# An exact-entmax and latent-attention decoder layer: its attention in four sequences in place of two, and its orders of work drawn up anew

## What was changed

The attention of each tile is split into two sequences of two head pairs (0 and 2 for tile 0, 1 and 3 for tile 1), each with its own semaphores, lower bound and Newton chains on 128x4. The first preparation jobs are x, memory, q, k; x is loaded first, and its turned halves lie in two banks, moved out by ACT and DVE. The load of wq is cut finer. The contexts of the latent attention are made and projected in halves, with the head order of its weights plain. The flag is read into each engine's register as soon as it is there. All orders and the idle matmuls are new. Every stage not shown follows by index: `j` becomes the sequence `n`, and `[:, j, :]` becomes `[:, j, mine]`.

```diff
+HALVES = 2
...
-    jobs = [("mem_t", 0), ("x_t", 0)]
-    for i in range(PAIRS):
+    jobs = [("x_t", 0), ("mem_t", 0), ("q", 0), ("k", 0)]
+    for i in range(1, PAIRS):
         jobs += [("k", i), ("q", i)]
...
+    if JOBS[n][0] == "x_t":
+        return EARLY_BANKS[n % 4], SCORE_BANKS[-1]
...
+        for n in range(TILES * self.halves):
+            threads[str(n)] = self.attention_stages(self.pairs_of(n))
...
-            threads["f"] = {"POOL": ["step_sq"], "DVE": ["worst", "flag"], "PE": ["turn_worst"]}
+            threads["f"] = {"POOL": ["step_sq", "ask"], "DVE": ["worst", "flag", "ask"], "PE": ["turn_worst", "ask"],
+                            "ACT": ["ask"], "SP": ["ask"]}
...
+        many = PAIRS // self.halves
+        return range(many * (n // TILES), many * (n // TILES + 1))
+
+    def heads_of(self, n):
+        ks = self.pairs_of(n)
+        return slice(2 * ks[0], 2 * ks[-1] + 2)
...
-              one("scores_lat"), one("turn_probs", 0, 0), one("turn_probs", 0, 1), one("contexts"), one("project_lat"),
-              one("turn_dense"), one("dense")]
+              one("scores_lat"), one("turn_probs", 0, 0), one("turn_probs", 0, 1), one("contexts", 0, 0),
+              one("contexts", 0, 1), one("project_lat", 0, 0), one("project_lat", 0, 1), one("turn_dense"), one("dense")]
         dve = [one("residual", 0), one("norm", 0), one("queries_out", 0, 1)]
...
-        dve = [("stats_mem", 0, 0, 0), ("hat_mem", 0, 0, 0), ("stats_x", 0, 0, 0), ("hat_x", 0, 0, 0)] + outs[1]
+        dve = [("stats_x", 0, 0, 0), ("stats_mem", 0, 0, 0), ("hat_x", 0, 0, 0), ("hat_mem", 0, 0, 0), ("x_half_out", 0, 0, 0)]
...
-    "SP": "ppppptu",
-    "PE": "ppppppppp0p000ppp1111pppppp00p00000000001111p1111p1111pp000000000000p111111111111000p00000tttt1111t1"
-           "tt1t11uuuututuututuututufuu",
-    "DVE": "pppppppp00000p0010010010000101000010101000010100001010101010p010001111111111111111101110111100000000"
-           "0000000000001001010101000011011010101010101010111111111111111101011010101110000000000000000000000000"
-           "10101010010000111101111111111111111111111111111111tftttttttutuutuuuuutuuttuftuuu",
-    "ACT": "pppppppp0000pp000111pp1000p10100100010110p01p1111000011p1000p100011110101100001011p00p10000111000111"
-           "00110p11110000111000111001111pt1tt11t1t1tuuutuuutuu",
-    "POOL": "pppp0p10101fttuputtuu",
+    "SP": "pppppftu",
+    "PE": "pppppp00pppp2233p1pp1pp222p2202000003p333331p1111p1pp0000002p222223pp33333111111p0p000t2t222tt11t1t1"
+           "tut33u33uutftutuututtuuututuuuuf",
+    "DVE": "ppppppp0000000p00p000223203223202p20203020211221232p323232321103221320120212321232303031301301030101"
+           "0310131313031312312132300101221002102102120120101030230320302032020201020230023013010302203203200131"
+           "3123123123131231231001033130130301310313030121021210101200120120102101202102130230022012010210203020"
+           "212101212112121212112121211311313113131113131311t3333333t333333t3333ftttttuftuutuuuuutuufttutuuu",
+    "ACT": "ppppp00pp02233p2211p223302221323pp2001002332003p330122313110pp2p21133000p0232310220p231320p323301121"
+           "211p122001p003322122p23311t33t11t333t3t3tutuuuuutfuu",
+    "POOL": "ppppp0213023102p31tftuuttuuf",
 }
 
 
...
-    ("u", "project", 0, 1): 93, ("p", "prep", 0, 0): 17, ("p", "prep", 22, 0): 8, ("p", "prep", 17, 0): 5,
-    ("0", "turn", 2, 1): 7, ("p", "prep", 18, 0): 3, ("p", "prep", 24, 0): 9, ("0", "turn", 1, 1): 2,
-    ("p", "prep", 3, 0): 1, ("0", "turn", 2, 0): 6, ("0", "turn", 0, 0): 2, ("1", "xi", 1, 0): 4,
-    ("0", "turn", 1, 0): 11, ("1", "scores", 0, 3): 1, ("1", "scores", 2, 2): 1, ("0", "turn", 1, 2): 2,
-    ("u", "turn_probs", 0, 1): 2, ("t", "project_lat", 0, 0): 1, ("t", "turn_probs", 0, 0): 1,
-    ("t", "project", 0, 1): 2, ("0", "scores", 2, 2): 1, ("0", "scores", 1, 1): 1,
+    ("p", "prep", 0, 0): 14, ("p", "prep", 14, 0): 34, ("2", "turn", 0, 2): 10, ("p", "prep", 24, 0): 4,
+    ("p", "prep", 20, 0): 4, ("p", "prep", 1, 0): 3, ("1", "scores", 0, 0): 2,
...
+        def ask(eng, name):
+
+            asked[name] = eng.alloc_register("general_asked")
+            eng.wait_ge(flag_step, 7)
+            eng.reg_load(asked[name], flag[0:1, 0:1])
...
+                    ins_ = nc.scalar.activation(x_t[:, 0, :], halves(prep_banks(n)[0])[:, 0, :], ACT.Identity,
+                                                scale=g_col[:, 0:1], bias=b_col[:, 0:1])
...
+                        sp.dma_start(x[:, :, :], ins["x"]).then_inc(ld_x, 16)
                         sp.dma_start(mem[:, :, :], ins["mem"]).then_inc(ld_mem, 16)
                         sp.dma_start(consts[:, :], ins["consts"]).then_inc(ld_consts, 16)
-                        sp.dma_start(x[:, :, :], ins["x"]).then_inc(ld_x, 16)
+                        sp.dma_start(wq[:, 0:1, :, :], ins["wq"][:, 0:1, :, :]).then_inc(ld_wq[0], 16)
                         sp.dma_start(wk[:, first], ins["wk"][:, first]).then_inc(ld_wk[0], 16)
-                        sp.dma_start(wq[:, 0:1, :, :], ins["wq"][:, 0:1, :, :]).then_inc(ld_wq[0], 16)
                         sp.dma_start(wk[:, rest], ins["wk"][:, rest]).then_inc(ld_wk[1], 16)
-                        sp.dma_start(wq[:, 1:PAIRS, :, :], ins["wq"][:, 1:PAIRS, :, :]).then_inc(ld_wq[1], 16)
+                        sp.dma_start(wq[:, 1:2, :, :], ins["wq"][:, 1:2, :, :]).then_inc(ld_wq[1], 16)
+                        sp.dma_start(wq[:, 2:PAIRS, :, :], ins["wq"][:, 2:PAIRS, :, :]).then_inc(ld_wq[2], 16)
                         sp.dma_start(wv[:, :], ins["wv"]).then_inc(ld_wv, 16)
...
                         if k == 0:
-                            nc.vector.scalar_tensor_tensor(sq_mean[:, j, :], mean, float(MEM), mean, ALU.mult,
+                            nc.vector.scalar_tensor_tensor(sq_mean[:, j, mine], mean, float(MEM), mean, ALU.mult,
                                                            ALU.mult)._wait_ge(
-                                                               w.moments_ready[j], s * evals + e + 1).then_inc(made, 1)
+                                                               w.moments_ready[n], s * evals + e + 1).then_inc(made, 1)
...
+                        nc.vector.tensor_scalar(x_t[:, 1, :], halves(prep_banks(at)[1])[:, 0, :], g_col[:, 1:2], b_col[:, 1:2],
+                                                ALU.mult, ALU.add)._wait_ge(prep_filled, at + 1).then_inc(x_half, 1)
...
-                        for side in range(2):
-                            for b in range(2):
-                                at = slice(XD * b, XD * (b + 1))
-                                for odd in range(2):
-                                    head, to = (slice(XD * n, XD * (n + 1)) for n in (odd, side))
-                                    ins_ = matmul(chunks(j)[to, 4 * odd:4 * odd + 4, at], kv_diag[head, j, b, head],
-                                                  probs_t[j][head, 4 * side:4 * side + 4, at], start=True, stop=True)
-                                    if (b, odd) == (0, 0):
-                                        ins_._wait_ge(*lat_there(j, "probs_out", side))
+                        bank_free(LATENT_BANKS[j][q], c, what)
+                        keep_warm(LATENT_BANKS[j][q], c, what)
+                        half = slice(4 * q, 4 * q + 4)
+                        for b in range(2):
+                            at = slice(XD * b, XD * (b + 1))
+                            for odd in range(2):
+                                head = slice(XD * odd, XD * (odd + 1))
+                                ins_ = matmul(chunks(j)[head, half, at], kv_diag[head, j, b, head],
+                                              probs_t[j][head, half, at], start=True, stop=True)
+                                if (b, odd) == (0, 0):
+                                    ins_._wait_ge(*lat_there(j, "probs_out", q))
                     elif stage == "project_lat":
-                        bank_free(one, c, what)
-                        if plan.fast:
-                            emptied_of(pe, "b", 3)
...
-        def both_paths(eng, n):
+        fast_plan = Plan(True, TURNS)
+        fast = programs(fast_plan, Signals(sem, "", fast_plan))
+        general_plan = Plan(False)
+        general = programs(general_plan, Signals(sem, "general_", general_plan))
+
+        def both_paths(eng, name, n):
 
             fast[n](eng)
-            asked = eng.alloc_register("general_asked")
-            eng.wait_ge(flag_step, 7)
-            eng.reg_load(asked, flag[0:1, 0:1])
-            with eng.If_ne(asked, 0):
...
```

More of the change, by code:

```diff
@@ L108, in __init__ @@
         self.evals = EVALS if fast else GENERAL_EVALS
+        self.halves = HALVES if fast else 1
         self.dve_resid = [x for x in DVE_RESID if fast]
@@ L239, with __init__, per_thread @@
 class Signals:
-    def __init__(self, sem, prefix):
+    def __init__(self, sem, prefix, plan):
         def per_tile(name):
             return [sem(f"{prefix}{name}{j}") for j in range(TILES)]
```

(143 more changed lines are left out.)

206 lines of the change are left out of this document (103 added, 103 removed).

## The computation

```python
# 1. attention over a memory of 256 rows, 8 heads of 128, three rounds
xi = layernorm(x) @ Wq.T;  K = layernorm(memory) @ Wk.T;  V = layernorm(memory) @ Wv.T
for _ in range(3):
    w = entmax15(einsum(xi, K) * beta)     # relu(s / 2 - tau) ** 2, each row sums to 1
    xi = einsum(w, V)
x = norm(x + xi @ Wo.T)
# 2. latent attention over 64 context rows of the own batch entry, 16 heads
kv = rope(ctx);  q_r = x @ Wq.T @ w_kc_q @ W_qr;  k_r = kv @ W_kr
x = norm(x + (softmax(q_r @ k_r.T) @ kv) @ w_kc_kv.T @ Wo.T)
# 3. a linear layer
x = norm(x + x @ (weight * scale[:, None]).T + bias)
```

## Where the time went without the edit

| what | us |
|---|---|
| three runs, median (lowest to highest) | 178.94 (177.0 to 178.97) |
| the profiled execution, its own time | 179.48 |
| its span on the slowest core (all cores 174.3 to 177.9) | 177.9 |
| PE busy / weight loads | 150.4 (85%) / 129.5 |
| DVE busy | 132.7 (75%) |
| ACT busy | 94.5 (53%) |
| POOL busy | 16.0 |
| first MAX8 on scores begins | 21.74 |
| last weights of the attention end on DVE | 130.53 |
| TensorE's clock, all slices but two near 45 | 0.9 and more of full speed |

### One profiled run, no edit

One profiled execution on the slowest core, in us unless ns is written; L12 is line 12 of the kernel. 1 busy time (PEld: TensorE's weight loads), 2 busy tenths in 40 slices (PEclk: granted clock), 3 DMA queues, 4 the chain that ended last, 5 costly groups with the idle time before them and its releaser, 6 DMA issues.

```text
span 177.9 us, 3392 instructions; the slowest of 8 cores (174.3 to 177.9 us)
## 1 busy us (share of the span) xinstructions
PE 150.4 (85%) x1145; PEld 129.5 (73%) x1145; DVE 132.7 (75%) x439; ACT 94.5 (53%) x222; POOL 16.0 (9%) x51
## 2 busy tenths in 40 slices
PE   6678999919989999998799869788999989988740
PEld 6566876609669778898699769678979978866520
DVE  2613458999958979999989999999971673795470
ACT  3130219397667598595993978397683333232000
POOL 3200405000000000000000000000020024021120
PEclk9999999985599999999999999999999999999997
DMA  4899999833330000005100000000000000000011
GB/s 79 129 357 345 299 287 237 249 133 123 85 92 0 0 4 2 4 0 157 79 0 4 2 2 4 0 0 0 0 4 0 4 0 2 4 2 0 0 35 39
DMA packets 3238, 12.27 MB, mean 69 GB/s; under 512 B 368, under 2 KB 1136, under 8 KB 2288
## 3 DMA queue, kind: packets, MB, share of 16 engines
q1 hardware_dynamic: 3216, 12.00, 23.6%
HBM read 11.74 MB, written 0.26 MB: 67 GB/s over the span
## 4 chain that ended last, share of the span: by engine, by line
PE 40%; DVE 30%; ACT 14%; DMA 6%; issue 4%; SPq 1%; POOL 0%; ACTq 0%; DVEq 0%
DVE moments L701 11%; ACT resid L595 7%; DMA wq<-wq_dram 6%; DVE top L669 5%; PE banks L1016 5%; PE banks L1054 4%; PE banks L994 4%; PE banks L1034 4%; DVE resid L693 3%; PE banks L1154 3%; ACT resid L588 3%; PE banks L1003 3%; PE banks L980 3%; ACT weights_t L604 2%; PE banks L1174 2%
## 5 line engine op out<-in xcount | busy, mean ns | idle before, releaser
L701 DVE BATCH_NORM_STATS2 moments<-resid 128x6 f32<-128x512 f32 x72 | 46.9, 695 | 4.5 <-ACT resid L595 2.7
L595 ACT ACTIVATE resid<-resid,neg_u 128x256 f32<-128x256 f32 x84 | 35.9, 501 | 11.1 <-DVE neg_u L732 10.9
L980 PE MATMUL banks<-idle 128*128 128x128 f32 x170 | 26.4, 307 | 5.6 <-ACT latent_o L456 3.8
L980 PEld LDWEIGHTS banks<-idle 128*128 128x128 f32 x170 | 24.5, 218 | 8.0 <-issue 7.5
L1016 PE MATMUL banks<-weights_t,v 128*128 128x128 f32 x192 | 24.1, 279 | 2.6 <-ACT weights_t L604 2.3
L1016 PEld LDWEIGHTS banks<-weights_t,v 128*128 128x128 f32 x192 | 22.4, 191 | 3.9 <-ACT weights_t L604 3.0
L588 ACT ACTIVATE resid<-banks,neg_low 128x256 f32<-128x256 f32 x48 | 18.2, 488 | 3.2 <-DVE neg_low L687 3.2
L669 DVE MAX8 top<-banks 128x8 f32<-128x256 f32 x48 | 18.0, 421 | 2.0 <-PE banks L994 1.8
L1003 PE MATMUL banks<-consts,resid 128*128 128x128 f32 x96 | 14.0, 279 | 5.2 <-DVE resid L693 3.0
L693 DVE TENSOR_SCALAR resid<-resid,neg_u 128x256 f32<-128x256 f32 x60 | 17.3, 347 | 0.4
L1003 PEld LDWEIGHTS banks<-consts,resid 128*128 128x128 f32 x96 | 10.4, 141 | 8.3 <-DVE resid L693 5.3
(11 more groups left out here) (131 smaller groups left out, 209.7 us busy)
## 6 DMA issues: line engine op xcount, KB each, us to landing
xwo<-xwo_dram SPq DMA_DIRECT2D x2, 1024.0 KB, 11.5
xwq<-xwq_dram SPq DMA_DIRECT2D x2, 1024.0 KB, 14.7
kcq<-kcq_dram SPq DMA_DIRECT2D x2, 768.0 KB, 14.3
wo<-wo_dram SPq DMA_DIRECT2D x1, 1024.0 KB, 13.9
wq<-wq_dram SPq DMA_DIRECT2D x1, 768.0 KB, 11.4
wqr<-wqr_dram SPq DMA_DIRECT2D x1, 768.0 KB, 18.1
wv<-wv_dram SPq DMA_DIRECT2D x1, 512.0 KB, 12.1
kckv<-kckv_dram SPq DMA_DIRECT2D x1, 512.0 KB, 18.5
```

The source lines that it names most:

```text
L595: ins_ = nc.scalar.activation(by_head(resid, j)[:, h, :], by_head(resid0, j)[:, h, :], ACT.Relu, bias=neg_u[:, j, h:h + 1])._wait_ge(w.sol ...
L701: ins_ = nc.vector.bn_stats(moments[:, j, 2 * k:2 * k + 2, :].rearrange("p h m -> p (h m)"), r.rearrange("p h n -> p n h"))._wait_ge(there ...
L980: matmul(banks[:, bank, 0:P], idle[:, :], idle[:, :], start=True, stop=True)
```

## Timing with the edit

Run time went down by 5.2%.

The changed kernel takes 169.38 us (median of 10 runs, 168.89 to 170.0), the kernel before 178.96 us in the same comparison. The ratio is 0.9484, with a 95% interval of 0.9451 to 0.9517: 5.2% faster, or 9.6 us. The forecast was 174.4 us, with a range that ended just above the result, at 169.5.

What follows compares the result with a forecast made beforehand. The prediction took DVE to bound the attention, with a drain led by TensorE behind it. Its terms, +6 - 3.5 - 4 - 2 - 1 = -4.5 us, gave 174.4 us, range 169.5 to 179.5.

Steps and rivals of the forecast that it cites:

- the drain gains about 2 us: Behind the attention: about 2 us gained, as half a tile's last Newton chain follows fewer moments and contexts start in halves.
- The term for the start: Before the attention: first scores follow six preparation jobs, not nine, and the first Newton chain needs two pairs; gain 4 us.
- The terms for the attention: On DVE in the attention: doubled small operations cost about 6 us; most idle time for ACT returns, 3.5 us.
- The forecast's rival: DVE's small operations stay at 0.12 us, adding 19 us: about 187, milder form near 179; slower by over 2%: chance 0.13.
- The early flag: At the span's end, after the last written row: the early read of the flag takes about 1 us out.

## Looking back

### Why the prediction had the direction right and half the size

The changed kernel takes 169.38 us where 174.4 were forecast, with a ratio to the kernel before of 0.9484 (0.9451 to 0.9517). The main cause of the gain is the close of the attention. From DVE's last attention weights to the statistics of tile 1's projection it took 14.7 us before and takes 5.9 now. The earlier start, 5.0 us, is second.

The failed step is the term "the drain gains about 2 us". The drain, from the last weights to the last written row, gained 8.2 us. The forecast counted a shorter last Newton chain and contexts in halves. Contexts in halves showed no gain: from the statistics of tile 1's projection to the last written row it takes 29.2 us after and 28.7 before. What the forecast put at nothing is how much of TensorE's work the new orders, with four staggered sequences, take out from behind the last weights. With two sequences the weights of tile 0's four pairs came between 114.4 and 118.5 us, 12 us before those of tile 1, and TensorE then had a run of work with waits of 0.6 us at most up to tile 1's projection: tile 0's products and projection, and behind the last weights also its turn of x, queries and scores, 5.3 us. With four, the first half tile's weights are there at 106.5 us, the second's at 113.5. TensorE turns, multiplies and projects them in the shadow of DVE, tile 0's projection ends at 119.6 and not 129.6, its latent front (turn of x, queries, scores) runs under the attention, and of tile 1 the turning and products of two pairs stay for the close. Moving just that front of the changed kernel behind the last weights again, with the orders of ACT and DVE following, made it 181.2 us, 11.8 us slower. Of this, 6.4 us are TensorE's longer close and 3.4 us its finished projection's wait until DVE, in its fixed order, had done tile 0's late softmax. Most of the rest goes with the low clock after TensorE's own wait: tile 1's 32 query matmuls took 5.65 us in place of 3.84. Moving the first half of tile 1's last products and its first projection too cost 2.9 us more, near the 3 us expected.

The term for the start was right: 4 us forecast, 5.0 measured to the first MAX8. Some 1.1 us of it come without the new orders: with the old ones, two sequences and x loaded first, core 0's first MAX8 moved from 20.73 to 19.64 us. With the changed kernel's TensorE making all q and k ahead of the first scores, the first MAX8 came 5.2 us later, the end 6.0 us later on core 0, and the kernel took 176.1 us. So DVE bounds the attention, as the forecast said.

The terms for the attention came out near in sum, in part by luck: +6 for 156 added small operations and -3.5 for idle time make +2.5, and the attention of the slowest core grew by 3.2 us. Counted from start to start, without waits, the small operations took 21.1 us before and 27.1 after, 0.13 and 0.09 us each, near the forecast's 0.12 and 0.08. But the moments took 2.1 us less, presumably as fewer of them are followed by an operation that waits for their end, so that the additions cost some 4 us. The same shows with the split alone, in the old orders: 4.2 us more than two sequences on core 0. DVE's waits fell from 6.1 to 2.5 us. The forecast saw only the 4.5 us ahead of moments, of which 2.2 went; 1.8 us ahead of maxima and 0.5 ahead of v were there too. Finally some 3 us of other work moved into this stretch, which the forecast didn't count: copies of q and k, and tile 0's row statistics.

The last Newton chain shows why a single duration or distance is no price. An operation that waits for the one before starts 0.20 us after it, independent ones 0.07 to 0.09, so that a second chain beside the first costs 0.05 us in all: 1.30 us for eight operations with two sequences, 1.35 us for sixteen with four. The Trainium skill, in "VectorE: DVE Perf Modes", section "The DRAIN you can't avoid", tells of eight copies that took the same time with a semaphore after each as with one at the end. For these small operations the trace doesn't agree: with a wait between them they start 0.20 us apart, without 0.07 to 0.09.

The forecast's rival, a split whose small operations stay at 0.12 us each, for 179 to 187 us, has a time that came true and a reason that didn't. The four sequences in the orders of before took 182.9 us, 2.3% above the kernel before, but their small operations took 0.09 us each, as in the changed kernel. What that run lacks is the rest: on core 0 its attention is 4.1 us longer than before, its close takes 14.7 us as before, and the part behind it 1.0 us more, against a start that is 1.6 us earlier. The split alone doesn't pay; with the new orders it does. With two sequences, the old orders, and all small parts of the change (x first, the finer load, the two banks, halves of contexts, the early flag), the kernel took 178.7 us, against 179.1. The early flag was forecast at 1 us. From the last row to the end of the span the slowest core takes 0.3 us less (4.0 and 3.7), which is within the spread of the cores before (3.3 to 4.8).

TensorE's clock was no term of the forecast, and gives 1.5 to 2 us. Before, TensorE idled 3.75 us ahead of 39.7 us on the slowest core, and the granted clock stood at 0.50, the 1.2 GHz level, from there to 49 us. The other cores show the same idle time (3.7 to 3.8 us) and the same level, but were back at 2.4 GHz by 42 to 45 us. Only on the slowest core did DVE then wait 2.0 us for ACT, which had waited for TensorE; that is its longer attention, and the spread of the cores, 174.3 to 177.9 us before, is 166.3 to 167.6 after. In the changed kernel the clock is at 2.4 GHz from 10 to 160 us. Without the 34 idle matmuls that stand there in place of a wait, TensorE idled 4.32 us, its clock was 0.67 from 40 to 50 us, DVE was busy only 7.46 of the next 10 us, and the kernel took 170.92 us: 1.5 us. The Trainium skill, "TensorE: Matmul & The Clock Gate", section "What's actually happening", says that "the default state is throttled, and activity releases the throttle"; this trace agrees, in that idle matmuls held the clock up and their absence let it fall.

Two things stay open. How much an order made with equal care for two sequences could gain isn't settled: one try by hand, with tile 0's last products and projections interleaved, took 184.9 us. And sequences cut otherwise than in halves weren't tried.

### What to carry to other kernels

When one engine bounds a stage and another bounds the stage behind it, look at how the first one's results arrive. Smaller, staggered portions let the second engine work off its share in the first one's shadow, and what counts is the work that it still has behind the last result. Split and order were worth something only together: the split in the old order cost 2.3%, and one order drawn up by hand without the split brought nothing. A few stages put back too late can cost more than their own length where other engines' queues run in fixed order: 5.3 us of TensorE's work cost 11.8. Price a small operation by the distance between starts in its own surroundings, not by its duration.

### What the runs showed of the hardware

- Two Newton chains on 128x4 side by side took 1.35 us, one on 128x8 1.30 us. The duration of one such operation changes little between 4 and 8 columns: 157 and 166 ns for the first of the chain, 166 and 166 for the fourth, 174 and 201 for the reciprocal.
- With tile 0's latent front put back behind the last weights, TensorE waited 2.94 us, and its granted clock stood at 0.50 from 144 to 150 us, soon after the wait; 32 matmuls that take 3.84 us at full clock took 5.65. Without the 34 idle matmuls it waited 4.32 us up to 37.1, and its clock averaged 0.67 from 40 to 50. In the changed kernel, whose longest wait between 5 and 160 us is 1.4 us, it is 0.99 over the span.
- Before, the same 3.75 us wait was followed by the low clock until 42 to 45 us on seven cores and until 49 us on the eighth, the slowest.
